# Slot rows that carry residual, probability and node number, and experts that scatter finished rows to the output

**Profiler page.** How to read it: one execution, slowest core, us unless ns; L and a number is a source line. 1 busy time by engine, 2 the same in 40 slices (tenths; PEclk the granted TensorE clock), 3 DMA queues, 4 the chain that set the end, 5 groups by cost and what they waited for, 6 DMA issues and landing times. The chain is left out here.

```text
span 1520.8 us, 20777 instructions
## 1 busy us (share of the span) xinstructions
PE 1018.7 (67%) x4059; PEld 662.2 (44%) x4060; DVE 970.7 (64%) x2394; ACT 432.1 (28%) x1253; POOL 540.6 (36%) x608
## 2 busy tenths in 40 slices
PE   0379936367777677767776777676785079999920
PEld 0245533244444444444443444443465046676620
DVE  6359977588888888888888888888672000000036
ACT  2212226133332233223332332233233012212211
POOL 1224244444554455545554555452001600000054
PEclk9989967676776677767777787778785579999965
DMA  4451240544555455545554555452000243323123
GB/s 141 70 159 62 66 125 1 153 126 141 164 169 156 134 164 164 166 132 156 168 165 133 160 170 168 135 148 83 1 0 12 76 149 116 133 93 129 47 71 112
DMA packets 86447, 179.36 MB, mean 118 GB/s; under 512 B 14980, under 2 KB 51910, under 8 KB 86414
## 3 DMA queue, kind: packets, MB, share of 16 engines
q0 software_dynamic: 39872, 117.67, 28.1%
q1 hardware_dynamic: 42125, 57.30, 11.7%
q10 hardware_dynamic: 4416, 4.01, 0.8%
HBM read 157.65 MB, written 21.63 MB: 118 GB/s over the span
## 5 line engine op out<-in xcount | busy, mean ns | idle before, releaser
L1099 PE MATMUL at_pa<-at_pv,at_hot 128*125 128x264 f32 x832 | 292.1, 495 | 47.4 <-DVE at_pv L1016 20.6
L1042 PE MATMUL at_pq<-q,at_hotT 125*128 x1248 | 222.7, 314 | 96.4 <-DVE at_prod L981 67.5
L845 POOL DMA_INDIRECT slot<-kv_d,idx x192 | 183.9, 958 | 199.5 <-ACT idx L854 146.8
L845 POOL DMA_INDIRECT at_slot<-kv_d,idx x192 | 183.5, 956 | 183.3 <-ACT idx L854 131.2
L1099 PEld LDWEIGHTS at_pa<-at_pv,at_hot 128*125 128x125 f32 x832 | 181.4, 236 | 138.6 <-issue 67.6
L1042 PEld LDWEIGHTS at_pq<-q,at_hotT 125*128 125x128 bf16 x1248 | 130.4, 104 | 178.6 <-issue 129.8
L973 DVE TENSOR_TENSOR agg<-agg,at_pa 125x264 f32 x416 | 176.4, 424 | 26.8 <-DVE agg L973 6.5
L1426 DVE TENSOR_TENSOR yb<-xp,b 128x256 f32<-128x256 f32 (+1 forms) x32 | 13.6, 425 | 270.2 <-PE xp L1457 270.2
L902 DVE TENSOR_REDUCE at_sc<-at_prod 128x16 f32<-128x512 f32 x208 | 139.0, 669 | 0.0
L860 ACT ACTIVATE at_habs<-iota_w,nloc_e 128x125 f32<-128x125 f32 x416 | 130.9, 385 | 0.0
L1482 POOL DMA_INDIRECT cb_y<-y_d,slot_i x25 | 35.5, 1419 | 256.7 <-PEq L1477 249.4
(11 more groups left out here) (295 smaller groups left out, 1404.8 us busy)
## 6 DMA issues: line engine op xcount, KB each, us to landing
w<-in_w SPq DMA_DIRECT2D x16, 1024.0 KB, 7.3
at_locrow<-loc_d SPq DMA_DIRECT2D x26, 500.0 KB
slots_d<-slot SPq DMA_DIRECT2D x7, 512.0 KB
kv_d<-vst SPq DMA_DIRECT2D x25, 128.9 KB
base<-in_x SPq DMA_DIRECT2D x5, 625.0 KB
kv_d<-kst SPq DMA_DIRECT2D x25, 125.0 KB
slot<-kv_d,idx POOLq DMA_INDIRECT x192, 3.7
at_slot<-kv_d,idx POOLq DMA_INDIRECT x192, 3.7
```

The costliest lines, as they stand in the source:

```text
L845: pool.indirect_dma_start(slot[par][:, u, :], None, m.kv_d, bass.IndirectOffsetOnAxis(ap=m.idx[:, par, u:u + 1].bitcast(U32), axis=0)).the ...
L1042: mm = pe.matmul(pq[j % 2][:, (u % 2) * D:(u % 2 + 1) * D], hotT[:, u, :], at(m.q3, window)[:, part, :], start=(part == 0), stop=(part == 2))
L1099: mm = pe.matmul(pa[u % 4][:, 0:H * VW], hot[:, u % 8, :], pv[:, u % 4, :, :].rearrange("p h c -> p (h c)"), start=True, stop=True)
```

**Starting point.**

| What | Before |
| --- | --- |
| Median of three runs | 1521.11 us |
| The profiled execution's own time | 1522.53 us |
| Span of its profile | 1520.8 us |
| Busy: TensorE / VectorE / ScalarE / GpSimd | 67% / 64% / 28% / 36% |
| Indirect gathers of the last stage | 25, of 125 rows of 1 KB |
| Last expert load `b<-in_b`: median from issue to landing | 7.1 us |
| Four 128x512 projection matmuls after 4.84 us without work / 9 us earlier, with no idle shown before them | 3.75 us / 1.88 us |

**Task.**

```python
x = x + gnn(layernorm(x)) + mix(layernorm(x))      # edge attention and linear attention
h = layernorm(x)
logits = h @ gate_w + gate_b
probs = softmax(logits)
idx = argmax(probs); prb = probs[idx]
pos = (cumsum(one_hot, 0) * one_hot).sum(-1) - 1
kept = pos < C                                      # C = 489
buf = zeros((E, C, D)).at[idx, where(kept, pos, C)].set(h, mode='drop')
hmid = relu(einsum('ecd,edf->ecf', buf, w1) + b1[:, None, :])
ybuf = einsum('ecf,efd->ecd', hmid, w2) + b2[:, None, :]
y = ybuf[idx, minimum(pos, C - 1)] * (prb * kept)[:, None]
return x + nan_to_num(y, nan=0.0, posinf=1e4, neginf=-1e4)
```

**Modification.** A slot row grows from 256 to 514 numbers: the normalized row, the residual, the probability and the node's number. The zero fill covers the wider rows and writes a node number outside the output into each empty slot. Routing stores the residual to the whole output, so that nodes that no expert takes have their value, and scatters the wide rows. Each expert multiplies by the probability, clips, adds the residual and scatters its rows to the output by their node numbers; rows with a number over 3124 are not written. The loads of an expert wait as before for the stores of the expert two before, which are now these scatters. The last stage goes.

```diff
@@ -29,6 +29,9 @@
 CAP = -(-5 * N // (4 * EX))
+RW = 2 * D + 2
+X2, PRB, NODE = slice(D, 2 * D), 2 * D, 2 * D + 1
+NOBODY = 1 << 20
 U = 16
@@ -396,11 +399,11 @@
 
-                sp.wait_ge(S.zero_made, 1)
+                sp.wait_ge(S.zero_made, 2)
                 rows = EX * CAP
-                for r in range(0, rows, 512):
-                    p = min(512, rows - r) // 4
-                    sp.dma_start(m.slots[r:r + 4 * p, :].rearrange("(p a) d -> p (a d)", a=4), zero[0:p, :]).then_inc(S.zero_out, 16)
+                for r in range(0, rows, 256):
+                    p = min(256, rows - r) // 2
+                    sp.dma_start(m.slots[r:r + 2 * p, :].rearrange("(p a) d -> p (a d)", a=2), zero[0:p, :]).then_inc(S.zero_out, 16)
 
@@ -410,11 +413,13 @@
                 sp.wait_ge(S.kv_stored[1], 12 * 32)
-                sp.wait_ge(S.zero_out, 16 * (-(-rows // 512)))
+                sp.wait_ge(S.zero_out, 16 * (-(-rows // 256)))
 
...
             def _(pool):
-                pool.memset(zero[:], 0.0).then_inc(S.zero_made, 1)
+                empty = zero.rearrange("p (a d) -> p a d", a=2)
+                pool.memset(empty[:, :, 0:NODE], 0.0).then_inc(S.zero_made, 1)
+                pool.memset(empty[:, :, NODE:RW].bitcast(I32), NOBODY).then_inc(S.zero_made, 1)
                 pool.memset(m.mixv[:, :, HID:HID + 1], 1.0)
@@ -1163,22 +1168,22 @@
                     dve.wait_ge(S.out_prod, t + 1)
-                    dve.tensor_tensor(at(m.base, t), at(m.base, t), po[par][:, 0:D], ALU.add).then_inc(S.x2_made, 1)
+                    dve.tensor_tensor(at(m.hx, t)[:, X2], at(m.base, t), po[par][:, 0:D], ALU.add).then_inc(S.x2_made, 1)
                     if isinstance(t, int) and t == 0:
...
                     dve.wait_ge(S.x2_made, t)
-                    dve.bn_stats(at(stats, t - 1), at(m.base, t - 1)).then_inc(S.x2_stats, 1)
+                    dve.bn_stats(at(stats, t - 1), at(m.hx, t - 1)[:, X2]).then_inc(S.x2_stats, 1)
                 norm(0, 0)
...
                 dve.wait_ge(S.x2_made, NT)
-                dve.bn_stats(stats[:, NT - 1], m.base[:, NT - 1]).then_inc(S.x2_stats, 1)
+                dve.bn_stats(stats[:, NT - 1], m.hx[:, NT - 1, X2]).then_inc(S.x2_stats, 1)
                 dve.wait_ge(S.x2_stats, NT)
...
                 with dve.Fori(0, NT) as t:
-                    dve.tensor_scalar(at(m.h, t), at(m.base, t), at(mean.rearrange("p (t o) -> p t o", o=1), t), at(var.rearrange("p (t o) -> p t o", o=1), t),
+                    dve.tensor_scalar(at(m.hx, t)[:, 0:D], at(m.hx, t)[:, X2], at(mean.rearrange("p (t o) -> p t o", o=1), t), at(var.rearrange("p (t o) -> p t o", o=1), t),
                                       ALU.subtract, ALU.mult).then_inc(S.h_made, 1)
@@ -1268,7 +1273,13 @@
         L = m.logit
+        prb = m.hx[:, :, PRB]
         with nc.Block() as block:
+            @block.sync
+            def _(sp):
+                sp.dma_start(out.rearrange("(t p) d -> p t d", p=TT), m.hx[:, :, X2]).then_inc(S.out_stored, 16)
+                sp.wait_ge(S.out_stored, 16)
+
             @block.gpsimd
@@ -1281,11 +1292,13 @@
                 pool.iota(node[:, :], pattern=[[TT, NT]], base=EX * CAP, channel_multiplier=1, allow_small_or_imprecise_dtypes=True).then_inc(S.rt_const, 1)
+                pool.iota(m.hx[:, :, NODE].bitcast(I32), pattern=[[TT, NT]], base=0, channel_multiplier=1).then_inc(S.nodes_made, 1)
+                pool.wait_ge(S.nodes_made, 1)
                 pool.wait_ge(S.slots_known, 1)
...
                     pool.indirect_dma_start(m.slots, bass.IndirectOffsetOnAxis(ap=put[:, t:t + 1].bitcast(U32), axis=0),
-                                            m.h[:, t, :], None).then_inc(S.scattered, 16)
+                                            m.hx[:, t, :], None).then_inc(S.scattered, 16)
                 pool.wait_ge(S.scattered, 16 * NT)
@@ -1298,10 +1311,10 @@
                 st.link(dve.tensor_tensor(pr[:, :, :], pr[:, :, :], spread(e1[:, :], 2, EX), ALU.mult))
-                st.link(dve.tensor_reduce(m.prb[:, :], pr[:, :, :], X, ALU.max))
+                st.link(dve.tensor_reduce(prb, pr[:, :, :], X, ALU.max))
 
                 dve.wait_ge(S.rt_const, 5)
-                st.link(dve.tensor_tensor(tmp[:, :, :], pr[:, :, :], spread(m.prb[:, :], 2, EX), ALU.is_equal))
+                st.link(dve.tensor_tensor(tmp[:, :, :], pr[:, :, :], spread(prb, 2, EX), ALU.is_equal))
                 st.link(dve.tensor_scalar(tmp[:, :, :], tmp[:, :, :], -float(EX), float(EX), ALU.mult, ALU.add))
@@ -1319,9 +1332,6 @@
                 st.link(dve.scalar_tensor_tensor(out=slot[:, :], in0=eid[:, :], scalar=float(CAP), in1=pos[:, :], op0=ALU.mult, op1=ALU.add))
-                st.then(dve.tensor_copy(m.slot_i[:, :], slot[:, :]))
-                st.then(dve.tensor_tensor(m.prb[:, :], m.prb[:, :], kept[:, :], ALU.mult))
-
                 st.link(dve.tensor_tensor(e2[:, :], slot[:, :], node[:, :], ALU.subtract))
@@ -1354,10 +1364,14 @@
         b2 = [sb(f"b2_{i}", [128, D]) for i in range(2)]
-        hb = [sb(f"hb_{i}", [128, MT, D]) for i in range(2)]
+        hb = [sb(f"hb_{i}", [128, MT, RW]) for i in range(2)]
         hT = [sb(f"hT_{i}", [128, 2, 512]) for i in range(2)]
         hm = sb("hm", [128, FC, 512])
-        yb = sb("yb", [128, MT, D])
+        yb = sb("yb", [128, 2, MT, D])
+        y = sb("y", [128, D])
+        fin = sb("y_fin", [128, D], I32)
+        lo = sb("y_lo", [128, D])
+        hi = sb("y_hi", [128, D])
         pt = [ctx.enter_context(nc.psum_tensor(f"xpt{i}", [128, 512], F32)) for i in range(2)]
@@ -1411,20 +1425,44 @@
                         turned(e + 1, 1 - par)
+                rounds(act, body, True)
+
+            @block.gpsimd
+            def _(pool):
+                def body(e, par):
                     for i in range(MT):
-                        act.wait_ge(S.y_ready, MT * e + i + 1)
-                        act.dma_start(m.y_d[bass.ds(e * CAP + 128 * i, sizes[i]), :], yb[0:sizes[i], i, :]).then_inc(S.y_stored, 16)
-                rounds(act, body, True)
-                act.wait_ge(S.y_stored, 16 * MT * EX)
+                        pool.wait_ge(S.y_ready, MT * e + i + 1)
+                        rows = slice(0, sizes[i])
+                        pool.indirect_dma_start(out, bass.IndirectOffsetOnAxis(ap=hb[par][rows, i, NODE:RW].bitcast(U32), axis=0),
+                                                yb[rows, par, i, :], None, bounds_check=N - 1, oob_is_err=False).then_inc(S.y_stored, 16)
+                for e in range(EX):
+                    body(e, e % 2)
+                pool.wait_ge(S.y_stored, 16 * MT * EX)
 
...
             def _(dve):
-                def body(e, par, k):
-                    wait(dve, S.y_stored, 16 * MT * e)
+                st = m.dve_steps.on(dve)
+
+                def body(e, par):
+                    wait(dve, S.y_stored, 16 * MT * (e - 1))
                     for i in range(MT):
+                        rows = slice(0, sizes[i])
+                        v, f, l, h = y[rows, :], fin[rows, :], lo[rows, :], hi[rows, :]
+
                         dve.wait_ge(S.down_prod, MT * e + i + 1)
-                        dve.tensor_tensor(yb[0:sizes[i], i, :], p2[i % 2][0:sizes[i], 0:D], b2[par][0:sizes[i], :], ALU.add).then_inc(S.y_ready, 1)
-                rounds(dve, body)
+                        st.link(dve.tensor_tensor(v, p2[i % 2][rows, 0:D], b2[par][rows, :], ALU.add))
+                        dve.sem_inc(S.down_read, 1)
+                        st.link(dve.tensor_scalar(v, v, hb[par][rows, i, PRB:PRB + 1], None, ALU.mult))
+
+                        wait(dve, S.y_ready, MT * e + i)
+                        st.then(dve.tensor_scalar(f, v, 0.0, 0.0, ALU.mult, ALU.is_equal))
+                        st.then(dve.tensor_scalar(l, v, 0.0, -1.0e4, ALU.min, ALU.max))
+                        st.link(dve.tensor_scalar(h, v, 0.0, 1.0e4, ALU.max, ALU.min))
+                        st.link(dve.tensor_tensor(l, l, h, ALU.add))
+                        st.link(dve.copy_predicated(l, f, v))
+                        dve.tensor_tensor(yb[rows, par, i, :], l, hb[par][rows, i, X2], ALU.add).then_inc(S.y_ready, 1)
+                for e in range(EX):
+                    body(e, e % 2)
 
@@ -1452,86 +1490,13 @@
                     for i in range(MT):
-                        wait(pe, S.y_ready, MT * e + i - 1)
+                        wait(pe, S.down_read, MT * e + i - 1)
                         for f in range(FC):
...
                 rounds(pe, body, True)
-
-
-def combine(nc, m, out):
...
@@ -1611,8 +1576,7 @@
     m.kv_d = dram("kv_d", (N, KV))
-    m.slots = dram("slots_d", (EX * CAP + N, D))
-    m.y_d = dram("y_d", (EX * CAP, D))
+    m.slots = dram("slots_d", (EX * CAP + N, RW))
     with ExitStack() as ctx:
@@ -1652,7 +1614,7 @@
             room = m.slot0.rearrange("p u c -> p (u c)")
-            ends = np.cumsum([0, 2 * WALL, 3 * D, D, CH * 130, 4 * D])
```

(20 more changed lines are left out.)

**Estimate beforehand.** Three places, each with its own limit: the removed tail, the projection behind the zero fill, and the experts' late loads stalling TensorE; -54 + 15.5 + 36 + 9 + 2 + 4 = +12.5 us gives 1533 us, range 1508 to 1555.

**After the run.** The kernel now needs 0.75% more time.

The changed kernel takes 1534.1 us (median of ten runs, 1531.38 to 1537.58), against 1522.9 us for the kernel before in the same comparison (1519.3 to 1527.79). The ratio is 1.0075, with a 95% interval of 1.006 to 1.009: slower by 11 us. The span of its profile is 1530.8 us, 10.0 us over the 1520.8 us of before.

A forecast was written before the change was run, and what follows sets the result against it.

The forecast's parts named there:

- routing: In routing: the wider scatter into the slots, sharing the engines with the new output store, costs 4 us.
- the zero fill: In the projection: the fill's extra 4.0 MB, at 246 GB/s, delay the row store and cost 15.5 us.
- the experts: In the expert loop: later, larger loads stall TensorE 6 us for each of six experts, 36 us, plus 9 us at half clock.
- The saving at the end: At the kernel's end: the 66.1 us tail goes, one tile's chain of about 12 us stays, saving 54 us.
- The first load: At the start of the experts: the first expert's load adds 2 us.
- The term for the clock: In the experts: after each stall TensorE runs at half clock for a few microseconds, 1 to 2 us each, 9 us.
- The rival: In the experts: more load slack and a held clock, only some 18 us lost, about 1507 us; chance of faster 0.22.

**Why the prediction was right.**

The forecast of 1533 us, 12.5 us slower, met 1534.1 us, and its main argument held: the experts give back most of what the last stage cost, because their loads come later. That the number came so close is luck: the terms behind the sum were off in both directions, routing by 10.4 us one way, the zero fill and the experts by some 13 us together the other, and made up for each other.

**The main cause of the outcome is the buffers' release.** Taking the last stage out saves 56.9 us, and the experts give 38.3 of them back, because an expert's loads may start only when the scatters of the expert two before have landed. That moment came 4.05 us later than in the kernel before, the larger loads then took some 1.4 us longer, and they had had about 1 us to spare. With a third set of buffers, so that loads wait for the expert three before, the kernel took 1496.68 us: 37 us less than the changed kernel, with the longer VectorE work and the scatters unchanged.

**The saving at the end** was put at 54 us, as one tile's chain would remain. It was 56.9 us. The rest after the last product's read is 9.2 us and not 12. VectorE's chain (3.2 us against 3) and GpSimd's start (0.86 against 0.4) were longer than forecast; the scatter landed 2.4 us after its issue, where the 3.7 us of routing's scatter had been taken for it; and the end of the program, for which the forecast left 4.9 us, took 2.8.

**The experts** were put at 45 us: six waits of 6 us and 9 us of slow matmuls. They cost 38.3: waits of 4.07 to 5.77 us, 27.8 us together, and 10.5 us of slow matmuls. The size of the wait was off in two of its parts. The loads started 4.05 us later and not 5: VectorE's part was 2.9 us, and GpSimd and the scatter's landing took 3.13 us against the 2.0 us of the plain store. And the 0.5 MB more of each load cost some 1.4 us and not 2 (10.7 us from the first load's start to the last landing, where it was about 9.3). The first load, put at 2 us more, took 1.1. The term for the clock held: after each of the six waits the transpositions took 1.78 to 1.89 us instead of 1.01. The Trainium skill, page "TensorE: Matmul & The Clock Gate", section "Part 1: The HAM clock gate (the "warmup" mystery)", has it that the engine's default is the halved clock and that work releases it. The traces agree: behind the waits the granted clock is 0.50 and the eight transpositions take 1.89 us, where they take 1.01 at 1.00, and both come back while TensorE works on.

**The zero fill** was put at 15.5 us for its extra 4.0 MB, by the 246 GB/s of a window before. The wait behind it grew by 7.8 us only (8.96 to 16.75); of the 9.2 us that the trace is late behind the projection, 1.0 was there ahead of the fill. Two things failed in this step. One is the rate: that window held the end of the small key loads and the stretch behind the fill as well. By itself the fill ran at 421 GB/s before and at 382 after, so that its 4.0 MB more are some 10 us. The other is that the wait was taken to end with the fill. Before, the fill was over at about 90 and the row store landed only at 97.88; after, it was over at about 103 and the store landed at 107.01. So the store's landing was some 8 us behind the fill's end before and 4 us after; why it drew nearer is not shown. No run took the fill away, so this term rests on the waits and on these rates alone.

**Routing** was put at 4 us, for wide scatters that share the engines with the new output store, and took 14.4. The step that failed was to treat this store as bytes. It is one transfer of 3.2 MB out of 125 partitions, and while it ran alone, the mean share of the 16 engines was 0.32; behind the last scatter it was 0.24 and then 0.04, and the experts waited. The store was under way for 56 us, beside all of the scatters, and these landed up to 17.6 us after their issue, the last of them some 9 us after the store. With the store cut into 112 and 13 partitions, bytes unchanged, it was over in some 14 us, the scatters landed within 7.4 us, routing took 10.2 us less and the kernel 1518.04 us. Why a scatter is late beside the uncut store, as when its packets queue behind the store's on the same engines, was not read from the traces. The Trainium skill, page "DMA: Bandwidth & Descriptors", section "Why a DMA increments its semaphore by 16 and not by 1", says that a transfer is spread over the largest number of engines, at most 16, that divides the outermost sizes of both its sides; worked out from this, 125 partitions get 5 and 112 get 16. The traces agree: five of sixteen would be a share of 0.31 and the uncut store shows 0.32, at 110 GB/s; the cut one shows 0.80, at 239 GB/s.

**The rival** named in the forecast, a time of 1507 us with only 18 us lost in the experts, did not come. The slack of the loads was as short as their median landing had it, about 1 us: 4.05 us of later start and 1.4 us of longer loads, less this 1 us, make 4.4, and the waits were 4.07 to 5.77. And the clock fell behind each of them.

**What to carry to other kernels.**

Before work is moved from a last stage into a loop, look at what the loop's completion releases: here a store's landing gave back a buffer, the loads behind it had 1 us of slack, and what was added ahead of the landing beyond that came back as a wait of TensorE in each round, mostly with a slow restart. A third set of buffers is part of such a change; releasing each buffer by its own last reader might do as well, but was not run. And read a transfer by its shape as well as by its bytes: when the engines' mean share is low while a single large DMA is under way, try it cut along another line before counting bytes.

**What the runs showed of the hardware that was not expected.**

- One 3.2 MB store out of 125 partitions kept the 16 DMA engines busy to 0.32 while it was alone, and was under way for 56 us; cut into 112 and 13 partitions it kept them busy to 0.80, was over in some 14 us, and let routing end 10.2 us sooner.
- GpSimd needs the same 1.19 us for a scatter of 125 rows whether a row has 1,024 or 2,056 bytes, with the same 0.30 us between two; the median landing went from 3.7 us to 9.0 us beside the uncut store, and to 5.8 us with the cut one; the longest from 3.8 us to 17.6 and 7.4.
- Waits of TensorE between 2.3 and 3.7 us, with the five clipping operations of the experts left out, left the clock up in two cases of six (2.32 and 2.85 us) and not in the others (2.42, 2.89, 3.18 and 3.73 us). Behind the 3.73 us it fell only after eight transpositions at full speed, which took 1.06 us; with the store cut, it did the same behind a wait of 4.32 us. The length of the wait alone doesn't say what follows, and that kernel's times spread over 17 us, where those of the other kernels spread over 2 to 9.
